# Sums in place of doubled copies, and the order of two kinds of load, in a recommendation kernel

### What is the reference?

```
# 2048 samples, 13 continuous and 26 category fields, embeddings of 64 floats, all float32
cont_emb = emb_table[:13][None] * conts[:, :, None]
cc = concatenate([cont_emb, emb_table[cates]], axis=1)        # 2048 x 39 x 64
gram = einsum('bfd,bgd->bfg', cc, cc)
pairs = gram[:, ROWS, COLS]                                   # the 741 pairs of fields
X = concatenate([cont_emb.reshape, cate_emb.reshape, pairs])  # 2048 x 3237
X = relu(layernorm(X @ W1 + b1, ln1_g, ln1_b))                # 1024 wide
X = relu(layernorm(X @ W2 + b2, ln2_g, ln2_b))                # 1024 wide
out = sigmoid(X @ Wout + bout)
```

### What does the change do?

Three edits. The low copies of the Gram operands are written by a tensor-tensor addition of the low half to itself instead of a tensor-scalar multiplication by 2. SyncE waits, before the first loads of the second stage, until the last group of the last tile's gathers has landed. The indirect DMA of the padding rows is issued between the second and the third group of the second tile's gathers instead of behind them all.

```diff
@@ block.sync
             sp.wait_ge(w1_free, 4)
             sp.wait_ge(h1_out, 16 * 2)
+            sp.wait_ge(gathered[NG - 1], 16 * 2 * (EK - GROUPS[NG - 1][0]) * TILES)
             load_h1(sp, 0, 0)
             load_h1(sp, 1, 1)
@@ block.gpsimd
-            def gather(x, par, first=False, tied=False):
+            def gather(x, par, first=False, tied=False, second=False):
 
                 pool.wait_ge(idx_done, x + 1)
                 stands_alone(pool)
                 for g, (a, b) in enumerate(GROUPS):
+                    if second and g == 2:
+                        pool.wait_ge(rows_in, 16)
+                        rows_under_zeros()
                     if not first:
@@
             gather(0, 0, first=True)
-            gather(1, 1)
-            pool.wait_ge(rows_in, 16)
-            rows_under_zeros()
+            gather(1, 1, second=True)
@@ block.vector, still_copy
                 dve.wait_ge(ts_lo, NG * x + n + 2)
                 to, x_lo = still_part(1, n, of)
-                last = TS(to, x_lo.bitcast(F32), 2.0, None, ALU.mult)
+                last = TT(to, x_lo.bitcast(F32), x_lo.bitcast(F32), ALU.add)
                 if of == 1:
                     last.then_inc(xg_lo, 1)
```

### What did one profiled run look like?

How to read it: one execution, slowest core, us unless ns; L and a number is a source line. 1 busy time by engine, 2 the same in 40 slices (tenths; PEclk the granted TensorE clock), 3 DMA queues, 4 the chain that set the end, 5 groups by cost and what they waited for, 6 DMA issues and landing times. The chain is left out here.

```text
span 798.8 us, 11844 instructions
## 1 busy us (share of the span) xinstructions
PE 743.2 (93%) x3583; PEld 596.2 (75%) x3583; DVE 553.4 (69%) x1703; ACT 502.4 (63%) x878; POOL 493.2 (62%) x451
## 2 busy tenths in 40 slices
PE   5777889999999999999998999999799999999995
PEld 1446668787787877878777787778678888888884
DVE  7348667776777767777676776777577555665568
ACT  2476768777577775877757677586667455355451
POOL 6777777777777777777777777777000334334432
PEclk9898989999999999999999999999899999999998
DMA  8999585755747577585675857658455011011000
GB/s 266 173 178 136 36 52 26 54 49 28 50 27 54 46 27 50 27 51 50 27 50 27 50 51 27 49 28 51 105 197 205 27 53 53 26 53 53 26 1 1
DMA packets 26232, 50.69 MB, mean 63 GB/s; under 512 B 10413, under 2 KB 10669, under 8 KB 26208
## 3 DMA queue, kind: packets, MB, share of 16 engines
q0 software_dynamic: 13344, 13.71, 42.1%
q1 hardware_dynamic: 10128, 27.97, 10.9%
q10 hardware_dynamic: 2736, 8.71, 2.7%
HBM read 41.96 MB, written 8.40 MB: 63 GB/s over the span
## 5 line engine op out<-in xcount | busy, mean ns | idle before, releaser
L481 POOL DMA_INDIRECT xb<-in_L_rec_emb_table,idx x416 | 424.5, 1020 | 132.2 <-issue 121.4
L516 PE MATMUL acc<-w_hi,x_hl 128*128 128x512 f32 x416 | 175.2, 421 | 7.8 <-DVE x_hl L1061 5.8
L518 PE MATMUL acc<-w_hi,x_hl 128*128 128x512 f32 x416 | 166.1, 399 | 0.0
L517 PE MATMUL acc<-w_lo,x_hl 128*128 128x512 f32 x416 | 165.2, 397 | 0.0
L500 POOL TENSOR_TENSOR raw_lo<-raw_lo,raw_hi 128x1024 f32<-128x1024 f32 x14 | 33.5, 2395 | 155.8 <-ACT raw_lo L947 155.8
L770 ACT CAST g_move<-x_hl 64x384 fp32r<-64x384 f32 (+1 forms) x192 | 125.8, 655 | 2.8
L765 ACT CAST g_still<-x_hl 64x384 fp32r<-64x384 f32 (+1 forms) x96 | 100.6, 1048 | 1.8
L516 PE MATMUL acc<-w_hi 128*128 128x512 f32 x256 | 101.1, 395 | 0.0
L516 PEld LDWEIGHTS acc<-w_hi,x_hl 128*128 128x128 f32 x416 | 80.2, 193 | 27.6 <-DVE x_hl L1061 5.6
L518 PE MATMUL acc<-w_hi,w_lo 128*128 128x512 f32 x256 | 100.0, 391 | 0.0
L517 PE MATMUL acc<-w_lo,w_hi 128*128 128x512 f32 x256 | 99.6, 389 | 0.0
(11 more groups left out here) (117 smaller groups left out, 1175.8 us busy)
## 6 DMA issues: line engine op xcount, KB each, us to landing
raw_lo<-in_L_rec_W SPq DMA_DIRECT2D x26, 512.0 KB, 9.5
h_scratch<-h_row ACTq DMA_DIRECT2D x16, 512.0 KB, 4.7
raw_hi<-h_scratch SPq DMA_DIRECT2D x16, 512.0 KB, 3.6
xb<-in_L_rec_emb_table,idx POOLq DMA_INDIRECT x416, 5.6
raw_hi<-in_L_rec_W SPq DMA_DIRECT2D x6, 512.0 KB, 7.5
raw_hi<-in_L_rec_b SPq DMA_DIRECT2D x1, 512.0 KB, 4.0
raw_hi<-in_L_rec_ln_g SPq DMA_DIRECT2D x1, 512.0 KB, 5.1
raw_hi<-in_L_rec_ln_b SPq DMA_DIRECT2D x1, 512.0 KB, 5.9
```

Source lines behind the costliest of these rows:

```text
L481: nc.gpsimd.indirect_dma_start(out=xb[:, f * DIM:(f + 1) * DIM], out_offset=None, in_=emb, in_offset=bass.IndirectOffsetOnAxis(ap=idx[:, p ...
L516: nc.tensor.matmul(o, a, w, start=first, stop=False)
L517: nc.tensor.matmul(o, a, v, start=False, stop=False)
L518: return nc.tensor.matmul(o, b, w, start=False, stop=last)
```

### What were the times without the change?

| | |
|---|---|
| median of three runs | 799.6 us |
| the profiled execution | 800.87 us, span 798.8 us |
| TensorE, matmul | 743.2 us busy (93%) |
| VectorE | 553.4 us busy (69%) |
| ScalarE | 502.4 us busy (63%) |
| GpSimd | 493.2 us busy (62%) |
| gathers (L481) | 416, 424.5 us busy, 132.2 us idle just before them |
| TensorE's granted clock | 0.98 |

### What did the forecast say?

The prediction took GpSimd's gathers and TensorE, both without slack until 567 us, as the bound. Winning back 4.5 + 2 + about 3 us of TensorE's time made 9.5 us less: 790 us, range 780 to 797 us.

### What happened to the run time?

New time over old: 1.0635, so slower.

The changed kernel takes 851.9 us (848.5 to 855.7, ten runs) against 799.8 us for the kernel before: 1.0635 times as long, 95% interval 1.0603 to 1.0668, so some 51 us slower. The profiled execution took 850.39 us, its span 848.3 us.

The account below looks back on a forecast made before the run.

Parts of the forecast that it names:

- GpSimd issues gathers back to back and has no slack: First stage, until 567 us: gathers of 0.94 us, 0.30 us between, 32.3 us for a tile's 26; TensorE is full too.
- The multiplication holds the gathers up: Each tile, at VectorE's pair of 64x896 low copies: gathers some 1.4 us too long.
- the 20 us that the prediction had put on it: GpSimd's chain: about 1.4 us a tile, some 20 us in all, to come off without the multiplication's hold-up.
- The addition doesn't: Low copies on VectorE: written by addition, they were expected not to hold up GpSimd's gathers.
- The addition takes as long as the multiplication: Low copies on VectorE: the sum had no term for longer additions, leaving a 64x896 copy at 1.2 us.
- the strongest way to the other side: Low copies: two-operand sums take 1.9 instead of 1.2 us per 64x896 copy, delaying VectorE; 808 us, slower by over 1%: 0.06.
- Slower by way of long sums, 808 us: 64x896 low copies: additions take 1.9 instead of 1.2 us and delay VectorE's chain; slower by over 1%: 0.06.
- TensorE's waits for gathers can be won back: TensorE's nine waits, 13.3 us: the last, 4.5 us, should go, and about 3 of the other 8.8 us.
- Held loads and moved padding rows, zero: Second-stage loads and padding-row DMA: these edits put at zero, since the gathers should land well ahead.
- the 6.5 us that the prediction counted on for the end of the stage: End of first stage: TensorE's last gather wait, 4.5 us, and about 2 us of lower-clock matmuls behind it should go.

Follow-up runs that it names:

- the other order: Kernel before, low copies walked samples innermost (reads side by side, writes 512 bytes apart): with the addition 849.9 us, ratio 1.0663; with the multiplication 847.7 us, single run.

### Why was the prediction wrong?

The main cause: the additions take 42.3 us more of VectorE than the multiplications did (2191 against 1212 ns for a 64x896 copy, 602 against 430 for a 64x384 one), on a chain that goes once round each tile with almost no slack, and TensorE, left idle by it, fell to its lower clock for some microseconds in 11 of 13 tiles. In those 13 tiles the delay took some 30 us and the lower clock some 21, against 6 us that the kernel before had lost in two slow tiles of its own. The addition alone made the kernel before take 849.6 us, ratio 1.0653; 38.1 us of useless statistics in the same place, with the multiplications kept, made it 855.2 us.

Point by point:

- **GpSimd issues gathers back to back and has no slack.** Right of the kernel before. But that both GpSimd and TensorE are full doesn't say that VectorE isn't. The prediction named two engines as full and gave VectorE's chain no term in its sum. From the pair of 64x896 copies to the third batch of Gram matmuls it had almost none: TensorE's idle time in front of that batch was 0.20 us before and ended by ScalarE's take-out, which itself waits behind VectorE's normalisation. This is the step that failed first: the path ran through VectorE.
- **The multiplication holds the gathers up.** The traces agree. Before, gathers of 2.3 us, or two of 1.6, fall on the pair of multiplications; walked in the other order, the multiplications held up none for long (mean 970 ns, not 1020), and the 416 gathers together took 20.9 us less, the 20 us that the prediction had put on it. The Trainium skill, "SBUF — State Buffer", section "Who interferes with whom", has single-input operations in a two-port mode take the port pair that VectorE shares with GpSimd. The trace agrees in that gathers stretched under these multiplications; that they ran in such a mode is not shown otherwise.
- **The addition doesn't.** Wrong, and it was the reason for the forecast. One pair of additions held two gathers for 2.74 and 1.86 us, and the mean rose from 1020 to 1074 ns: 22.3 us more of gathers instead of 20 less. The same section of the Trainium skill infers that a sum of two SBUF inputs, which takes only the read side of the shared pair, leaves the writing of descriptors alone; here the measurement differs, and decides. What this hold-up would cost by itself is open: it made GpSimd's own chain some 35.7 us a tile (26 gathers of 1074 ns and 0.30 us between), nearly as long as VectorE's delay made the turn.
- **The addition takes as long as the multiplication.** This is the term that was put at nothing without a reason: the sum had none for it, only the strongest way to the other side had. The additions took 42.3 us more. The Trainium skill, "VectorE: DVE Perf Modes", section "Why `tensor_tensor` can't do 2×_2P or 4×", says that an operation with two tensors has no second read port left to take two elements a cycle; the trace agrees in direction, 602 against 430 ns and 2191 against 1212 ns, but not in the other order of walk, where both took the same (1766 and 1759 ns).
- **Slower by way of long sums, 808 us.** The right mechanism, priced too low. It gave a 64x896 copy 1.9 us (2.19 measured) and left the 64x384 ones as they were, so 22 us of added VectorE time (0.7 us x 32) instead of 42.3; and it let little more than a third of that reach the end, where 50 us of loss came from 42.3 us of copies. The excess over the copies is the clock. In the turns that kept it at 1.00 the 2.65 us of added copies cost some 2.3 us, in those with a mean clock of 0.95 some 3.9 us, and of 0.91 some 4.8 us. In one tile, behind 0.9 and 1.6 us of idling, 6 us at a granted clock of 0.51, and the leg in which that lay took 8.94 instead of 6.42 us. The additions in the 64x384 copies alone (11.4 us added, 4 to 5 us lost, clock at 1.00) show the same, that without it part of a delay is absorbed.
- **TensorE's waits for gathers can be won back.** They did shrink, from 13.3 to 4.5 us, but TensorE was late for another reason.
- **Held loads and moved padding rows, zero.** Slightly off. With the multiplication put back they gave 796.4 us beside 801.4 us, ratio 0.9955, and TensorE waited 1.48 us instead of 4.48 us for the last gathers. From the normalisation of the 14th tile to that of the 15th it took 33.8 us instead of 37.4, so 3.6 of the 6.5 us that the prediction counted on for the end of the stage came with these two edits, in one profile each, and with gathers as long as before (mean 1021 ns).

### What carries over to other kernels?

Before an operation is replaced by an equal one to spare a neighbour, time the new form at its own shape and strides: here the same elements took 1212, 1759, 1766 or 2184 ns by operation and order of walk. An engine at 69% busy can still be the chain; look for the spot where the bottleneck's wait ends on it, and count its slack there, in tenths of a microsecond. A delay above that slack can cost more than itself if it leaves TensorE idle often enough to lower its clock.

### What did the runs show of the hardware?

- Additions with both inputs in SBUF held up the gathers that GpSimd was issuing: 2.74 and 1.86 us in place of 0.94 each, under a pair of 4.36 us. The reverse did not show: in the last tile, when all gathers were out, the pair took 4.55 us, no less.
- The same multiplication took 1212 ns with 512 bytes between reads and 8 between writes and held gathers up, and took 1759 ns with reads side by side and 512 bytes between writes and held up nearly none. The Trainium skill, "SBUF — State Buffer", section "Door 1: The DMA port swizzle (why `[64,N]` ≈ `[32,N]`)", says that each access that crosses to a new line of 16 bytes pays a penalty; the trace agrees in that 64x896 copies with wide write steps take 1.96 to 1.97 ns a column and the 128x1024 subtractions 1.20 ns. In the other order, with reads that step by 512 bytes and writes by 8, the multiplication took 1.35 ns a column, so crossing lines cost it less there.
- ScalarE shows a cost of the layout too, without any second input: its copies of 64x896 columns took 1845 ns into `g_still` and 941 ns into `g_move`.
- TensorE's clock followed idling of a few microseconds spread over a tile: 0.51 from 333 to 339 us in one tile after, 1.00 over the same work before. It wasn't the same in every tile: with 2.4 and 3.1 us of idling in a turn two turns kept 1.00, where eleven with 2.3 to 3.7 us fell to 0.95 or 0.91.
